# Router groups, statistics, logits and loads moved in the head of a recurrent-times-experts kernel

**Profile.** The page is one execution under the profiler, slowest core; times in us unless marked ns, Lnnn a source line. Parts: engine busy times, 40 slices in busy tenths (PEclk is TensorE's granted clock), DMA queues, the critical chain, the costliest instruction groups (busy, mean ns, idle before and its releaser), DMA issues.

```text
span 1107.4 us, 19070 instructions
## 1 busy us (share of the span) xinstructions
PE 1022.6 (92%) x5440; PEld 838.0 (76%) x5440; DVE 899.7 (81%) x1996; ACT 689.0 (62%) x1233; POOL 386.0 (35%) x407
## 2 busy tenths in 40 slices
PE   4779999999999999999999699999897999999996
PEld 4457787777777767777676577777777999999996
DVE  5799888998988889888899979786554777887775
ACT  2638565676856758566585559567363665666664
POOL 3105314111101011010110065657804666666663
PEclk9879999999999999999999899999998999999998
DMA  8424230101101011010110011062602333333320
GB/s 290 166 76 134 77 114 19 39 4 55 57 0 57 0 57 57 0 57 0 57 38 20 10 49 58 1 190 79 221 31 78 104 110 103 110 111 104 100 71 16
DMA packets 60113, 80.79 MB, mean 73 GB/s; under 512 B 7806, under 2 KB 47359, under 8 KB 60034
## 3 DMA queue, kind: packets, MB, share of 16 engines
q1 hardware_dynamic: 48658, 54.69, 15.5%
q0 software_dynamic: 11392, 25.32, 7.6%
HBM read 65.17 MB, written 26.49 MB: 83 GB/s over the span
## 4 chain that ended last, share of the span: by engine, by line
PE 59%; DVE 19%; issue 7%; ACT 7%; POOL 6%; another core or an unknown queue 1%; DVEq 1%; DMA 1%; ACTq 0%; POOLq 0%
PE psKV L926 13%; PE psM L997 11%; PE psM L865 9%; PE psM L877 5%; POOL sorted_list L414 2%; DVE arena L1392 2%; PE psM L914 2%; DVE arena L1335 2%; PE psT L830 2%; ACT arena L619 2%; PE psR L786 2%; PE psM L895 2%; PE psR L1009 2%; DVE bnst L1314 2%; ACT arena L524 2%
## 5 line engine op out<-in xcount | busy, mean ns | idle before, releaser
L926 PE MATMUL psKV<-arena 128*128 128x256 f32 x1024 | 232.5, 381 | 4.1 <-ACT arena L619 4.1
L926 PEld LDWEIGHTS psKV<-arena 128*128 128x128 f32 x1024 | 192.9, 191 | 44.0 <-issue 17.7
L421 POOL TENSOR_SCALAR lnw<-mv 128x4 f32<-128x4 f32 x32 | 18.9, 592 | 509.5 <-DVE mv L1318 509.4
L997 PE MATMUL psM<-arena 128*128 128x128 f32 x1152 | 142.0, 277 | 0.0
L997 PEld LDWEIGHTS psM<-arena 128*128 128x128 f32 x1152 | 135.9, 194 | 0.1
L895 PE MATMUL psM<-mix_hi,wfk_hi 128*128 128x512 f32 x256 | 106.4, 416 | 21.8 <-ACT arena L615 21.6
L571 ACT ACTIVATE arena<-psM 128x512 f32<-128x512 f32 x64 | 36.5, 589 | 131.6 <-PE psM L865 131.6
L1335 DVE SCALAR_TENSOR_TENSOR arena<-arena,vecs 128x512 f32<-128x512 f32 x160 | 109.9, 746 | 0.0
L482 POOL DMA_INDIRECT out_dram<-arena,out_idx x72 | 83.9, 1165 | 73.9 <-DVE row_idx L1506 38.5
L524 ACT ACTIVATE arena<-s_ring,cf 128x256 f32 (+1 forms) x128 | 66.4, 591 | 58.9 <-POOL cf L426 58.7
L897 PE MATMUL psM<-mix_hi,wfk_lo 128*128 128x512 f32 x256 | 101.0, 394 | 0.0
(11 more groups left out here) (206 smaller groups left out, 2419.7 us busy)
## 6 DMA issues: line engine op xcount, KB each, us to landing
desk<-in_x SPq DMA_DIRECT2D x16, 512.0 KB, 4.8
arena<-in_x SPq DMA_DIRECT2D x16, 512.0 KB
desk<-in_xT SPq DMA_DIRECT2D x16, 512.0 KB, 4.3
xs_rows<-s_ring SPq DMA_DIRECT2D x16, 512.0 KB
xs_rows<-in_x SPq DMA_DIRECT2D x16, 512.0 KB
desk<-in_W SPq DMA_DIRECT2D x8, 512.0 KB
arena<-in_W SPq DMA_DIRECT2D x8, 512.0 KB
out_dram<-arena,out_idx POOLq DMA_INDIRECT x72
```

The source lines that it names most:

```text
L926: ins = pe.matmul(psKV[:, j // 2, (j % 2) * C:(j % 2 + 1) * C], kf2[:, h, j * P:(j + 1) * P], wfv[:, h, :], start=(h == 0), stop=(h == HC ...
L997: ins = pe.matmul(psM[:, i % 2, f * P:(f + 1) * P], w1_t[i % 2][:, k, f * P:(f + 1) * P], xnT[i % 2][:, k, :], start=(k == 0), stop=(k == ...
```

**Timings so far.**

| what | value |
|---|---|
| median of 3 runs | 1107.13 us |
| the profiled execution: its own time, its span | 1109.16 us, 1107.4 us |
| busy share PE, PEld, DVE, ACT, POOL | 92%, 76%, 81%, 62%, 35% |
| chain that ended last: PE, DVE, issue, ACT, POOL | 59%, 19%, 7%, 7%, 6% |
| granted clock, 30 to 40 us; 40 to 50; 50 to 60; 60 to 70; 70 to 80 | 1.00; 0.81; 0.50; 0.50; 0.99 |
| DVE busy in 40 to 110 us, of 70 us | 66.96 us |
| PE busy in 120 to 200 us, of 80 us | 80.00 us |
| one statistics group on DVE (L1075 x4, L1079 x4, L1082) at 74.5 us | 1.37 + 0.38 + 0.20 us |
| one copy of logits on DVE (L1089) | 0.19 us |
| the first scans of rounds 0 and 1 (DVE L1392) start at | 44.52 us, 89.49 us |
| one router group (PE L786 x16) at 80.85 us | 1.85 us |
| load of 512 KB, issue to landing | 4.3 us (xT), 4.8 us (x) |

**Computes.**

```python
xn = _layernorm(x)                       # shared by both branches
s = _L0_attn_ref(xn, ...)                # RWKV block
g = _silu(_L0_ffn_ref(xn, Wg, W1, W2))   # expert branch
return x + s * g

# RWKV block
x = _ln(x, ln0); h = _ln(x, ln1); xx = _time_shift(h)
k = Wk @ (h*tmk + xx*(1-tmk)); v = Wv @ (...tmv); sr = sigmoid(Wr @ (...tmr))
x = x + Wo @ (sr * _wkv(w, time_first, k, v))   # a recurrence over time
h2 = _ln(x, ln2); xx2 = _time_shift(h2)
x + sigmoid(Wfr @ (...cmr)) * (Wfv @ square(relu(Wfk @ (...cmk))))

# expert branch: 8 experts, each takes its best 1024 tokens
logits = xt @ Wg; probs = softmax(logits)
top_idx = top_k(probs.T, 1024)           # then one expert per token
out += gate * (gelu(xt @ W1[e]) @ W2[e])
```

**Modification.** The loads come in another order: the first statistics read `x_in`, so the first token load is gone; `wo` has a semaphore of its own. One router group (2) instead of two stands between the first turn and the first projections, and groups 3 to 7 follow the projections, before round 0. The remaining groups and statistics are spread by tables. ScalarE keeps the logits, four groups at a time, where VectorE kept each one. VectorE halves `wo` in round 0, and prepares the other weights at point 3 of round 0. ScalarE rounds `wfk` in round 0. In round 0 `wkv_gap` goes between `embed_scale` and `embed_shift`. Rounds 1 and 2 are unrolled on TensorE and ScalarE. GpSimd's program is untouched.

```diff
@@ SyncE
-            load_tokens(0)
             sp.dma_start(x_in, xrows[:, 0:J, :]).then_inc(S["x_in"], 16)
-            load_tokens(1)
...
+            load_tokens(1)
             load_channels(0)
+            load_tokens(2)
             load_channels(1)
             load_weights("proj_w_in", (wk[:], WkT), (wv[:], WvT), (wr[:], WrT))
-            for n in (2, 3):
-                load_tokens(n)
-                load_channels(n)
-            load_weights("weights_in", (wo[:], WoT), (wfv, WfvT), (wfk, WfkT), (wfr, WfrT))
+            load_tokens(3)
+            x_free(1)
+            load_x(1)
+            load_channels(2)
+            load_weights("wo_in", (wo[:], WoT))
+            load_channels(3)
+            load_weights("weights_in", (wfv, WfvT), (wfk, WfkT), (wfr, WfrT))
+            load_tokens(4)
+            load_channels(4)
...
+            load_tokens(5)
+            for n in (5, 6, 7):
+                load_channels(n)
+            x_free(2)
+            load_x(2)
+            load_channels(8)
+            load_channels(9)
...
@@ ScalarE
+            def keep_logits(k):
+                act.wait_ge(S["logits_done"], 4 * k + 4)
+                act.activation(logits[:, k * 4 * J * E:(k + 1) * 4 * J * E], psR[:, 0:4 * J * E], ACT.Copy
+                               ).then_inc(S["logits_kept"], 1)
             def round_(b, ffn=True, ahead=True, softmax=False, further=True):
                 logs(b)
+                if not ffn:
+                    keep_logits(0)
...
+                else:
+                    keep_logits(1)
+                    act.wait_ge(S["weights_in"], 16 * 3)
+                    act.activation(wfk_hi[:], wfk, ACT.Copy).then_inc(S["wfk_hi_done"], 1)
                 if ahead:
                     take_kvr(b + 1, 0, 2)
+                if isinstance(b, int) and b == 1:
+                    keep_logits(2)
                 norm2(b)
...
@@ TensorE
+            def router(n):
+                q = n % 4
+                pe.wait_ge(S[f"xta_in{n % 2}"], n // 2 * 16 + 16)
+                if n >= 4:
+                    pe.wait_ge(S["logits_kept"], n // 4)
...
+            ROUTERS = ((), (8,), (9,), ()), ((10,), (11,), (12,), (13,)), ((14,), (15,), (), ())
             def router_point(b, point):
-                router(b * 4 + (4 + point), point, b * 2 + (2 + point // 2))
+                for n in ROUTERS[b][point]:
+                    router(n)
...
-            router(2, 2, 1)
-            router(3, 3, 1)
+            router(2)
             pe.wait_ge(S["proj_w_in"], 48)
             project(0, 0, 1, 2)
-            pe.wait_ge(S["halved"], 1)
+            for n in range(3, 8):
+                router(n)
             round_(0, router_point, ffn=False)
-            with pe.Fori(1, ROUTER_ROUNDS) as b:
+            pe.wait_ge(S["halved"], 2)
+            for b in range(1, ROUTER_ROUNDS):
                 round_(b, router_point)
@@ VectorE
+            STATISTICS = ((), (), (4,), (5, 6)), ((7,), (8,), (9,), (10,)), ((11,), (12,), (13,), (14, 15))
             def router_point(b, point):
-                statistics(b * 4 + (4 + point), point % 2, b * 2 + (2 + point // 2))
-                keep_logits(b * 4 + point, point)
+                if b == 0 and point == 3:
+                    prepare()
+                for n in STATISTICS[b][point]:
+                    statistics(n)
...
-            statistics(0, 0, 0)
+            statistics(0)
             router_weights()
+            statistics(1)
             v.wait_ge(S["pow_ready"], 8)
             fetch(0)
-            statistics(1, 1, 0)
...
             wkv_start(0)
-            prepare()
             round_(0, router_point, ffn=False)
```

More of the change, by code:

```diff
@@ L232, in rwkv_times_moe @@
         psR = ctx.enter_context(nc.psum_tensor("psR", [P, 512], F32))
-        names = """waited params_in ident_in consts_in xa_in0 xa_in1 xta_in0 xta_in1 weights_in proj_w_in wg_in halved
+        names = """waited params_in ident_in consts_in wo_in xa_in0 xa_in1 xta_in0 xta_in1 weights_in proj_w_in wg_in halved
         a_step a_stats logits_done logits_kept wg_mean wg_ready decay_exp pool_const columns_set
@@ L325, in _ @@
             sp.dma_start(ids_sb, token_ids).then_inc(S["consts_in"], 16)
+            load_tokens(5)
[5 more added lines that the diff above has]
+            load_channels(9)
             sp.dma_start(sorted_list, pad_rows).then_inc(S["pads_out"], 16)
-            x_free(1)
-            load_x(1)
-            for n in (4, 5):
+            for n in (6, 7):
                 load_tokens(n)
[L333 to L343, removed]
+                load_channels(n + 4)
+            load_tokens(8)
+            x_free(3)
+            load_x(3)
+            for n in range(9, 13):
+                load_tokens(n)
+                load_channels(n + 3)
+            store_s(0)
+            sp.wait_ge(S["s_out"], 16)
+            x_free(4)
+            load_x(4)
+            for n in (13, 14, 15):
+                load_tokens(n)
             store_s(1)
@@ L505, in _ @@
         def _(act):
-            act.wait_ge(S["params_in"], 48)
-            act.activation(wneg[:], vecs[:, :, V["decay"]], ACT.Exp).then_inc(S["decay_exp"], 1)
             def norm0(b):
@@ L682, in _ @@
             norm0(0)
+            act.wait_ge(S["params_in"], 48)
+            act.activation(wneg[:], vecs[:, :, V["decay"]], ACT.Exp).then_inc(S["decay_exp"], 1)
             norm1(0)
             affine1(0)
-            act.wait_ge(S["weights_in"], 16 * 4)
-            act.activation(wfk_hi[:], wfk, ACT.Copy).then_inc(S["wfk_hi_done"], 1)
             take_kvr(0, 0, 2)
@@ L694, in _ @@
             round_(0, ffn=False)
-            with act.Fori(1, ROUTER_ROUNDS) as b:
+            for b in range(1, ROUTER_ROUNDS):
                 round_(b)
@@ L777, in router_weights @@
                 pe.wait_ge(S["wg_ready"], 1)
[L779 to L783, removed]
+            def router(n):
[3 more added lines that the diff above has]
+                    pe.wait_ge(S["logits_kept"], n // 4)
                 for j in range(J):
                     for k in range(CH):
-                        ins = pe.matmul(psR[:, (q * J + j) * E:(q * J + j + 1) * E], xta[q % 2][:, k, j * P:(j + 1) * P],
+                        ins = pe.matmul(psR[:, (q * J + j) * E:(q * J + j + 1) * E], xta[n % 2][:, k, j * P:(j + 1) * P],
                                         wgc[:, k * E:(k + 1) * E], start=(k == 0), stop=(k == CH - 1))
                 ins.then_inc(S["logits_done"], 1)
+            ROUTERS = ((), (8,), (9,), ()), ((10,), (11,), (12,), (13,)), ((14,), (15,), (), ())
             def router_point(b, point):
-                router(b * 4 + (4 + point), point, b * 2 + (2 + point // 2))
+                for n in ROUTERS[b][point]:
+                    router(n)
             def sum_bit(b, point):
@@ L870, in project_out @@
                 wait_run(pe, S["att_done"], CH * b + CH)
-                if not (isinstance(b, int) and b == 0):
+                if isinstance(b, int) and b == 0:
+                    pe.wait_ge(S["halved"], 1)
+                else:
                     wait_run(pe, S["relu_done"], HC * b)
@@ L957, in _ @@
             router_weights()
-            router(0, 0, 0)
-            router(1, 1, 0)
+            router(0)
+            router(1)
             turn1(0)
-            router(2, 2, 1)
-            router(3, 3, 1)
+            router(2)
             pe.wait_ge(S["proj_w_in"], 48)
             project(0, 0, 1, 2)
-            pe.wait_ge(S["halved"], 1)
+            for n in range(3, 8):
+                router(n)
             round_(0, router_point, ffn=False)
-            with pe.Fori(1, ROUTER_ROUNDS) as b:
+            pe.wait_ge(S["halved"], 2)
+            for b in range(1, ROUTER_ROUNDS):
                 round_(b, router_point)
@@ L1050, in decay_parts, with halve_wo @@
                 v.tensor_scalar(half_u[:], vecs[:, :, V["first"]], 0.5, None, ALU.mult)
+            def halve_wo():
+                v.wait_ge(S["wo_in"], 16)
+                v.tensor_scalar(wo[:].rearrange("p k n -> p (k n)"), wo[:].rearrange("p k n -> p (k n)"), 0.125, None,
+                                ALU.mult).then_inc(S["halved"], 1)
             def prepare():
-                v.wait_ge(S["weights_in"], 16 * 4)
-                v.tensor_scalar(wo[:].rearrange("p k n -> p (k n)"), wo[:].rearrange("p k n -> p (k n)"), 0.125, None, ALU.mult)
+                v.wait_ge(S["weights_in"], 16 * 3)
                 v.tensor_scalar(wfv.rearrange("p k n -> p (k n)"), wfv.rearrange("p k n -> p (k n)"), 0.5, None,
@@ L1059, in prepare @@
                 v.tensor_tensor(wfk_lo[:], wfk, wfk_hi[:].bitcast(F32), ALU.subtract).then_inc(S["halved"], 1)
-                v.wait_ge(S["halved"], 1)
             def router_weights():
@@ L1068, in router_weights, with statistics @@
                 ins.then_inc(S["wg_ready"], 1)
-            def statistics(b, i, g):
-                st = Steps(v, S["a_step"], 2, b, S["waited"])
```

(34 more changed lines are left out.)

**Effect.** Change in run time: +1.3%.

The change made the kernel slower: 1121.82 us (median of 4 runs, 1120.75 to 1125.01) against 1107.80 us (median of 4, 1106.48 to 1110.54), a ratio of 1.0132 with a 95% interval of 1.0106 to 1.0158. No engine's busy time moved by more than 1%.

A forecast was written before the change was run, and what follows sets the result against it. It took VectorE to bound the kernel from about 37 to 97 us and TensorE after 101 us. The terms +1.5 + 7 + 2.5 - 3.7 gave about +7, cut to +5: 1112 us, range 1104 to 1119.

The forecast's parts named there:

- the main mechanism: Rounds 1 and 2: GpSimd's scale block, late, precedes rstd; ScalarE's norm and relus queue, TensorE stalls 6 to 8 us (round 1).
- The head's gain is spent by the second scan: Before round 1: output projection near 68 instead of 71.5 us, yet second scan near 91 instead of 89.5; +1.5 us.
- The first projections: Before round 0: one router group instead of two ahead of them; first scan starts 2.8 us earlier.
- The five router groups ahead of round 0: Groups 3 to 7 before round 0's first turn: about 3.5 us each at half clock, group 7 done near 60 us.
- GpSimd's block costs 7 us in round 1 and 2.5 in round 2: Scale block ahead of rstd: TensorE stalls 6 to 8 us in round 1, 2 to 3 in round 2; +7 and +2.5.
- Two router groups less are worth 3.7 us: TensorE's bound stretch: two router groups at 1.85 us each leave it, -3.7 us.
- TensorE is the bound: After 101 us the chain of waits runs almost wholly on TensorE, so work taken out there counts.
- Some of it will be absorbed: Whole sum: about +7 us reduced to +5 us for absorption.

**Why the prediction was wrong.**

The forecast was slower, 1112 us, by at most 1119; it came to 1121.8. The direction and the main mechanism were right. The sum was too small, most of all because it credited 3.7 us for two router groups taken off TensorE, of which nothing reached the end.

**Main cause of the outcome.** The change moved statistics groups 7 and 11 of VectorE to the first point of rounds 1 and 2 and left GpSimd's program alone. GpSimd does the scales of groups 4 to 7 (8 to 11), 10.1 and 11.7 us here, before the round's LayerNorm rstd (one over the standard deviation). So the rstd waits for a block that has nothing to do with it, ScalarE's norm waits 7.75 us (round 1) and 4.43 us (round 2), and TensorE waits 7.04 and 3.21 us for the relus behind that norm. With GpSimd's block put behind the rstd and all else of the change kept, the ratio to the kernel before was 1.0008 (0.9985 to 1.0030) in place of 1.0132; with the late statistics alone put into the kernel before, it was 1.0114 (1.0070 to 1.0157).

The Trainium skill's page "PSUM — Partial Sum Buffer", section "Engine vs sequencer instructions", states that the queues of ScalarE, VectorE and GpSimd are strict FIFO. The trace agrees: the moments were ready at 98.43 us and the rstd that reads them began at 105.39, as soon as the block ahead of it was done.

**The head's gain is spent by the second scan.** Nearly so: the second scan (`wkv_state` of round 1, on VectorE) was forecast 1.5 us late and came 1.0 us early. The first projections were indeed earlier and the first scan started 3.1 us sooner. Of 6.2 us at the residual of round 0 (the addition behind its output projection), 5.2 went back to VectorE, which prepares the weights (3.3 us) and takes one more statistics group (1.9 us) before the second mix. The five router groups ahead of round 0 were forecast at some 3.5 us each, at the low clock. Only the last two took that, 3.6 us each; the first took 1.85 us at the full clock, and the next two 5.87 us together, as the clock fell in the middle of them. The last ended at 58.5 us and not near 60, and the output projection was through at 65.3, not 68.

**GpSimd's block costs 7 us in round 1 and 2.5 in round 2.** Right in mechanism, small in size: from scan to residual the rounds took 7.9 and 4.0 us longer. The norm of round 1 came 19.9 us after the scan, near the 21 of the forecast, but partly by luck: the forecast took the block at the 13.8 us it had lasted before, and with the 6.6 us ahead of it and the 1.8 us that the rstd had taken, its own figures give 22. The block lasted 10.1 us and the rstd 2.9. With the block behind the rstd the norm came 12.1 us after the scan, and round 1 took 25.1 us, so the block's true price there was 9.0 us. The kernel before had been 1.2 us above that. The 2.5 us of round 2 had no working behind them. With the block behind the rstd in round 1 alone, round 2 still took 35.7 us against 30.5 with both moved, so the block's price there was 5.2 us.

**Two router groups less are worth 3.7 us.** This is the step that failed most: the term was -3.7, and what the traces show in its place is -0.5 us between the residual of round 2 and the scan of round 3. TensorE itself did get ahead: it started the hidden layer of round 3 only 7.2 us later than before the change (200.36 against 193.16 us), where the residual of round 2 had been 10.8 us late. But VectorE was busy for 19.66 of 20 us (180 to 200 us) with two statistics groups in a row, and did not follow. In round 3 TensorE then waited 5.4 us for ScalarE (2.78, 2.39 and 0.21), against 0.97 before, and ended the output projection 12.2 us late. The forecast read TensorE's busy 80 of 80 us (120 to 200 us) before the change as "TensorE is the bound", and did not ask what stood right behind it.

**Round 3 was left out of the sum.** Statistics groups 14 and 15 both come at the end of round 2. GpSimd's third block then began 5.0 us ahead of the scan where it had been 7.5, ended 8.6 us after it (4.8 before), and VectorE's routing scores waited 2.92 us for it with the moments behind them; ScalarE's norm started 19.0 us after the scan against 17.0, and the round took 1.9 us more. That is read from the traces alone. The late groups do not do it by themselves: with nothing but the statistics made late in the kernel before, the block began 5.4 us ahead of the scan, took 11.3 us in place of 13.6, VectorE waited 0.23 us, and the round took 30.0 us as before. Why the block took some 2 us more here is open. With the other two blocks moved behind the rstd the same 1.9 us stayed and used up what had been gained since the second scan, where 0.1 us of the head's gain was left.

**Some of it will be absorbed.** 2 us were taken off for this, and nothing was absorbed. By the landmarks the measured terms are -1.0 + 7.9 + 4.0 - 0.5 + 1.9 = +12.3, with the trace at +12.2 at the scan of round 4 (each term is rounded); the forecast had +1.5 + 7 + 2.5 - 3.7 = +7, cut to +5.

**What to carry to other kernels.**

When work is moved on one engine, follow its consumers: a helper engine with an unchanged program may do that consumer's block ahead of something urgent, and the block's lateness lands on everything that waits for it in order. Here the repair was a change of order on GpSimd, which none of the moved code touched. And take no credit for work removed from a full engine before you have read which engine is second in that stretch.

**What the runs showed of the hardware.**

Router groups (matmuls of 8 columns) neither kept TensorE's clock up nor raised it. Windows of the changed kernel (busy time of PE, PEld, DVE, ACT, POOL, then granted clock, DMA share, GB/s):

```profile
45.00:46.00 1.00, 0.91 (x9) 0.94 (x9) 1.00 (x3) 1.00 (x1) 0.00 (x0) 1.00 0.52 201
46.00:47.00 1.00, 1.00 (x9) 1.00 (x8) 1.00 (x2) 0.99 (x3) 0.00 (x0) 0.65 0.09 16
...
50.00:60.00 10.00, 9.68 (x45) 9.49 (x46) 8.34 (x14) 2.08 (x4) 1.20 (x2) 0.50 0.63 192
60.00:70.00 10.00, 10.00 (x42) 7.45 (x41) 8.56 (x23) 4.01 (x5) 1.35 (x3) 0.83 0.16 56
...
80.00:90.00 10.00, 3.28 (x8) 2.33 (x8) 9.79 (x27) 4.80 (x7) 0.00 (x0) 0.69 0.46 157
```

After a wait of 2.51 us TensorE took up router groups 4 and 5 at 45.09 us, and the clock fell from 1.00 to 0.50 between 46 and 47 us, while it was busy with them. It was busy for 9.68 of 10 us at 50 to 60 us, with router groups and from 58.3 us the first turn, and the granted clock stayed at 0.50, the 1.2 GHz level; it rose while the output projection ran, whose 16 instructions took 5.07 us against 6.03 in the kernel before. It fell again in the idle 6.72 us before 86.78: a hidden-layer matmul then took 0.63 us, against 0.39 to 0.40 at the full clock.

GpSimd's power instruction took from 1.01 us for 4 columns, 2.28 and 2.64 for 12, and 2.9 to 3.8 for 16. The small instructions around it had no fixed price: one of 16 columns took from 0.21 to 2.79 us depending on where it fell, and the whole block for groups 4 to 7 took 13.8 us in the kernel before (from 84.3 us on), 10.1 in the changed one (from 95.2) and 11.1 behind the rstd (from 101.3). The Trainium skill's page "GPSIMD Engine Reference", section "1. Specifications", says that GpSimd's SBUF interfaces are shared with VectorE, with contention from VectorE's instructions with two SBUF inputs, among others. The 2.79 us one ran beside VectorE's mixes, a subtraction and the start of a scan, which read two inputs, so the trace fits that. But the same instruction beside VectorE's mixes in round 2 of the kernel before (from 182.75 us on) took 0.78 us, so two inputs alone do not set the size, and no run here isolates the cause.
